# Phase two of a linear-attention and FP4 feed-forward kernel: one gate/up PSUM buffer given to a second transpose buffer, and a shorter scheduling window

### Which function is being tuned?

```python
xn = layernorm(x)
q, k, v = heads(xn @ Wq.T), heads(xn @ Wk.T), heads(xn @ Wv.T)
q, k = elu(q) + 1, elu(k) + 1
kv, ks = sum_n k v^T, sum_n k                # per head
attn = (q @ kv) / max(q . ks, 1e-6)
local = conv3(xn) + conv_b
s = (attn + local) @ Wp.T + bp
def fp4_linear(a, w): return q4(a) @ q4(w).T # q4: FP4 per block of 16, scale max|a|/6
h = silu(fp4_linear(xn, w_gate)) * fp4_linear(xn, w_up)   # 1024 -> 2816
g = silu(fp4_linear(h, w_down))                           # 2816 -> 1024
out = x + s * g
```

### What was edited?

In phase two the third gate/up buffer psG3 goes, and psT2, a PSUM tile for four transposes, takes its place. The ring of gate/up buffers has two members instead of three, so every block's gate product goes to psG1 and its up product to psG2. The transposes of phase two go in groups of at most 4, alternately to psT and psT2, each group with its own eviction: 4 and 2 for a segment of 768, 4 for that of 512, 4 and 4 for the attention output. The transposes ahead of phase two stay as they were. The scheduling window of phase two is 8 tiles instead of 16.

```diff
         def transpose_group(src_ap_fn, nchunks, dst_t, dst_buf, loc_fuse=None,
-                            evac="V", dst_off=0, src_bufs=()):
+                            evac="V", dst_off=0, src_bufs=(), alt=False):
...
-            step = 4 if os.environ.get("KTS", "0") == "1" else KC
+            step = 4 if alt else KC
             for j in range(0, nchunks, step):
                 m = min(step, nchunks - j)
-                hf = (j // 4) % 2 if step == 4 else 0
+                hf = (j // 4) % 2 if alt else 0
+                pst = (psT if hf == 0 else psT2)
                 pb = f"psT{hf}"
                 for c in range(m):
-                    E("T", lambda e, jj=j + c, cc=4 * hf + c: e.transpose(
-                        psT[:, cc, :], src_ap_fn(jj), ident_b[:]),
+                    E("T", lambda e, jj=j + c, cc=c, p_=pst: e.transpose(
+                        p_[:, cc, :], src_ap_fn(jj), ident_b[:]),
                       reads=rsrc + ["ident", pb], writes=[pb])
...
-        psG3 = psa("psG3", [P, 512], F32)
+        psT2 = psa("psT2", [P, 4, P], BF16)
...
-        psGs = [(psG1, "psG1"), (psG2, "psG2"), (psG3, "psG3")]
+        psGs = [(psG1, "psG1"), (psG2, "psG2")]
...
-                    pg, ng = psGs[gctr[0] % 3]
-                    pu, nu = psGs[(gctr[0] + 1) % 3]
+                    pg, ng = psGs[gctr[0] % 2]
+                    pu, nu = psGs[(gctr[0] + 1) % 2]
                     gctr[0] += 2
...
-                                src_bufs=(f"hqA{sp2}", f"hqB{sp2}"))
+                                src_bufs=(f"hqA{sp2}", f"hqB{sp2}"), alt=True)
...
-                            xamb, loc_fuse=(locv, locb), src_bufs=("u20", "u21"))
+                            xamb, loc_fuse=(locv, locb), src_bufs=("u20", "u21"),
+                            alt=True)
...
             for j in range(NT):
-                if j % 16 == 0:
+                if j % 8 == 0:
                     em.begin_sched()
                 p2_tile(j)
-                if j % 16 == 15 or j == NT - 1:
+                if j % 8 == 7 or j == NT - 1:
                     em.end_sched()
```

More of the change, by code:

```diff
@@ L449, in transpose_group @@
                     if evac == "A":
-                        E("A", lambda e, jj=j + dst_off, mm=m, h_=hf: e.activation(
+                        E("A", lambda e, jj=j + dst_off, mm=m, p_=pst: e.activation(
                             dst_t[:, jj:jj + mm, :].rearrange("p c q -> p (c q)"),
-                            psT[:, 4 * h_:4 * h_ + mm, :].rearrange("p c q -> p (c q)"),
+                            p_[:, 0:mm, :].rearrange("p c q -> p (c q)"),
                             AF.Copy),
@@ L455, in transpose_group @@
                     else:
-                        E("V", lambda e, jj=j + dst_off, mm=m, h_=hf: e.tensor_copy(
+                        E("V", lambda e, jj=j + dst_off, mm=m, p_=pst: e.tensor_copy(
                             dst_t[:, jj:jj + mm, :].rearrange("p c q -> p (c q)"),
-                            psT[:, 4 * h_:4 * h_ + mm, :].rearrange("p c q -> p (c q)")),
+                            p_[:, 0:mm, :].rearrange("p c q -> p (c q)")),
                           reads=[pb], writes=[dst_buf], cost=160 + m * P)
@@ L461, in transpose_group @@
                     loc_t, loc_buf = loc_fuse
-                    E("V", lambda e, jj=j, mm=m, h_=hf: e.scalar_tensor_tensor(
+                    E("V", lambda e, jj=j, mm=m, p_=pst: e.scalar_tensor_tensor(
                         dst_t[:, jj:jj + mm, :].rearrange("p c q -> p (c q)"),
-                        psT[:, 4 * h_:4 * h_ + mm, :].rearrange("p c q -> p (c q)"), 1.0,
+                        p_[:, 0:mm, :].rearrange("p c q -> p (c q)"), 1.0,
                         loc_t[:, jj:jj + mm, :].rearrange("p c q -> p (c q)"),
```

### What does the profiler show before the change?

One profiled execution on the slowest core, in us unless ns is written; L12 is line 12 of the kernel. 1 busy time (PEld: TensorE's weight loads), 2 busy tenths in 40 slices (PEclk: granted clock), 3 DMA queues, 4 the chain that ended last, 5 costly groups with the idle time before them and its releaser, 6 DMA issues.

```text
span 3759.6 us, 41442 instructions; the slowest of 8 cores (3728.7 to 3759.6 us)
## 1 busy us (share of the span) xinstructions
PE 2250.7 (60%) x11664; PEld 1135.6 (30%) x11664; DVE 2431.1 (65%) x4363; ACT 935.7 (25%) x1372; POOL 1774.0 (47%) x1431
## 2 busy tenths in 40 slices
PE   0444454524554444067777776777777777777776
PEld 0232233323332222023333333333333333333332
DVE  3887877778778887056565565656556556565665
ACT  1433344244433332111111111111111111111111
POOL 1555555545555555044444444444444444444443
PEclk9766667666666666567777778776678877778677
DMA  5222221121222211700001000010000000001000
GB/s 165 67 74 62 71 70 57 62 79 62 73 68 65 71 48 56 246 31 26 29 26 32 29 26 28 26 34 26 29 28 26 29 31 26 29 26 34 26 12 23
DMA packets 71747, 190.39 MB, mean 51 GB/s; under 512 B 9345, under 2 KB 16305, under 8 KB 71522
## 3 DMA queue, kind: packets, MB, share of 16 engines
q1 hardware_dynamic: 38418, 83.66, 7.1%
q0 software_dynamic: 16976, 57.95, 4.8%
q10 hardware_dynamic: 16128, 46.14, 4.1%
HBM read 127.95 MB, written 59.77 MB: 50 GB/s over the span
## 4 chain that ended last, share of the span: by engine, by line
PE 29%; DVE 24%; issue 19%; POOL 11%; DMA 11%; ACT 5%; DVEq 1%; POOLq 0%; ACTq 0%; SPq 0%
PE psG L880 8%; PE psDown L928 7%; PE psG L885 6%; PE psDown L981 4%; DVE u2am L373 3%; DVE bscale L358 3%; DVE u2am L377 2%; POOL qv L368 2%; DMA qv<-wpT 2%; DVE u2am L380 2%; PE psT L445 2%; DMA qv<-x 2%; POOL xhq L396 2%; DMA qfm_d<-qfm_s 2%; POOL u2am L393 2%
## 5 line engine op out<-in xcount | busy, mean ns | idle before, releaser
L880 PE MATMUL psG<-wgT_q,xqr 128*128 128x512 bf16 (+1 forms) x1792 | 599.4, 401 | 90.8 <-DVE hB L899 70.5
L885 PE MATMUL psG<-wuT_q,xqr 128*128 128x512 bf16 (+1 forms) x1792 | 547.6, 392 | 67.0 <-DVE fA L896 66.1
L368 POOL TENSOR_TENSOR qv<-qv,brs 128x512 f32<-128x512 f32 (+2 forms) x264 | 317.6, 1211 | 416.9 <-DVE brs L366 354.9
L928 PE MATMUL psDown<-wdT_q,hqloc 128*128 128x512 bf16 x1408 | 439.2, 464 | 54.8 <-ACT hqloc L450 54.5
L393 POOL TENSOR_TENSOR u2am<-u2am,u 128x768 bf16<-128x768 bf16 (+1 forms) x128 | 202.1, 1579 | 464.1 <-DVE u2am L380 460.0
L445 PE MATMUL psT<-ident_b,wqchunk 128*128 128x128 bf16 x528 | 98.3, 299 | 402.6 <-POOL wqchunk L396 244.7
L893 ACT ACTIVATE fA<-psG 128x512 f32<-128x512 f32 (+1 forms) x224 | 112.7, 503 | 731.3 <-POOL loc L865 385.9
L688 PE MATMUL psV<-xnfm_s,wC 128*128 128x128 bf16 x2048 | 268.4, 259 | 28.6 <-DVE v_tm L677 28.0
L880 PEld LDWEIGHTS psG<-wgT_q,xqr 128*128 128x128 bf16 x1792 | 198.8, 113 | 280.7 <-issue 246.8
L373 DVE TENSOR_SCALAR u2am<-qv 128x512 bf16<-128x512 f32 (+2 forms) x264 | 163.2, 619 | 185.4 <-POOL qv L368 180.5
L388 POOL TENSOR_TENSOR u2am<-u2am,wqchunk 128x512 bf16<-128x512 bf16 (+1 forms) x136 | 176.9, 1316 | 222.8 <-DVE u2am L380 221.6
(11 more groups left out here) (144 smaller groups left out, 4574.7 us busy)
## 6 DMA issues: line engine op xcount, KB each, us to landing
x_sb<-x ACTq DMA_DIRECT2D x32, 512.0 KB, 3.5
qv<-x ACTq DMA_DIRECT2D x32, 512.0 KB, 3.4
out<-qv SPq DMA_DIRECT2D x64, 256.0 KB, 2.0
wstage<-wg SPq DMA_DIRECT2D x22, 512.0 KB
wstage<-wu SPq DMA_DIRECT2D x22, 512.0 KB
xnfm_d<-xnfm_s POOLq DMA_DIRECT2D x32, 256.0 KB, 2.4
xqfm_d<-xqfm_s POOLq DMA_DIRECT2D x32, 256.0 KB, 2.7
qfm_d<-qfm_s POOLq DMA_DIRECT2D x32, 256.0 KB, 2.6
```

Source lines behind the costliest of these rows:

```text
L368: lambda e: e.tensor_tensor(qvp.rearrange("p (b k) -> p b k", k=16), qvp.rearrange("p (b k) -> p b k", k=16), rs_b, ALU.mult), qb + [rb], qb),
L880: e.matmul(p_[:, 0:w_], xqv[:, k_, :], wgT_q[:, k_, a_:a_ + w_], start=(k_ == 0), stop=(k_ == KC - 1))),
L885: e.matmul(p_[:, 0:w_], xqv[:, k_, :], wuT_q[:, k_, a_:a_ + w_], start=(k_ == 0), stop=(k_ == KC - 1))),
L928: E("T", lambda e, l_=lc, g_=gk, h_=half, q_=hql: e.matmul(psDown[:, h_ * 512:(h_ + 1) * 512], q_[:, l_, :], wdT_q[:, g_, h_ * 512:(h_ + 1 ...
```

### What were the times without the change?

| | before |
|---|---|
| time, median of 2 runs | 3753.89 us (3741.89 to 3765.89) |
| the profiled execution's own time | 3761.1 us |
| span of its slowest core (core 3) | 3759.6 us |
| PE, DVE, ACT, POOL busy, whole span | 60%, 65%, 25%, 47% |
| in the stretch 1800 to 3700 us: PE, DVE, ACT, POOL busy | 1406.6, 1127.5, 339.1, 861.1 us of 1900 |
| TensorE's granted clock in that stretch | 0.75 of full speed |

### What was expected?

Phase two was taken as bound by TensorE's fixed order. Added waits less shorter evictions, 2.5 us over 32 tiles, gave 80 us, 96 us with the edges, taken as 75 us: 3829 us, range 3725 to 3930 us.

### Did it help?

The edit cost 1.2% of the run time.

| | before | after |
|---|---|---|
| time, median | 3756.91 us (10 runs, 3741.89 to 3765.89) | 3797.77 us (11 runs, 3791.46 to 3809.53) |
| ratio, 95% interval | | 1.0117 [1.0099, 1.0135] |
| span of the profiled slowest core | 3759.6 us (core 3) | 3805.7 us (core 7) |
| 1800 to 3700 us: PE, DVE, ACT, POOL busy | 1406.6, 1127.5, 339.1, 861.1 us | 1380.6, 1058.4, 353.3, 840.7 us |
| granted clock in that stretch, that core | 0.75 | 0.75 |

The changed kernel is 1.2% slower, about 44 us by the ratio. The two slowest cores had the same granted clock in phase two, so the clock does not make the difference between them.

A forecast was written before the change was run, and what follows sets the result against it.

The forecast's parts named there:

- the main cause: Gate/up buffers, two instead of three: while tanh waits for the convolution, TensorE prepares two products instead of three; 2 us a tile.
- The class held to be the likeliest: Whole kernel: slower by over 2%, chance 0.48, against 0.42 for within 2% and 0.1 for faster by over 2%.
- Another 2 us for the three places where a block of 256 follows one of 512.: Gate/up products in phase two: another 2 us a tile where 256 directly follows 512; down matmuls fill the other places.
- The shorter evictions, 1.5 us a tile.: Transpose evictions: perhaps half of the 47.2 us wait before down matmuls and of attention's 39.1 us goes; 1.5 us a tile saved.
- Two more window edges, 16 us.: Phase two scheduling windows: an edge stretches its tile to 76.0 us against 68, so two more cost about 16 us.
- "TensorE gets some back", 21 us.: TensorE's other waits, shared with GpSimd and VectorE: fewer stalls there, so 75 us is taken instead of 96 us.

### Why was the prediction right in direction and where its sum went wrong?

The forecast was 3829 us, slower for the lost buffer, in a range of 3725 to 3930 us; the kernel took 3797.77 us. The sign, the main cause and its price were right. The class held to be the likeliest, slower by over 2%, did not come: the change cost 1.2%. The path was wrong, as the forecast added up waits of TensorE as if that engine set the time. Of its other terms one cost nothing that the runs resolve, one was three times too large, and one was right only taken alone.

**The main cause.** Each tile's hidden columns are made in seven blocks, and the second block is the 256 columns behind the first 512. With three gate/up buffers TensorE has the gate product of the second block ready while GpSimd's convolution still holds the tiles that tanh writes; with two it can only start that product after the convolution and the first block's tanh and multiplication. The second tanh then comes 4.19 us behind the first, not 2.33 us, and GpSimd's first scaling of the quantization waits 8.1 us, not 6.5 us. Quantization is a serial chain from there through all four segments, and the next tile's convolution starts only behind the tile's end, so the delay of 1.7 us adds up over the 32 tiles: 1.7 x 32 = 54 us, of 62 us measured for two buffers alone (3811.94 against 3750.10 us). Giving only the second block of each tile the third buffer back restored the old time (3754.62 against 3751.96 us, ratio 0.9997 [0.9975, 1.0018]); giving it to all blocks but the second left 3805.43 us. The prediction put 2 us a tile on this step, and that size was right, though it is a delay of the quantization and not a wait added to TensorE's time.

**"Another 2 us for the three places where a block of 256 follows one of 512."** This step failed. The waits exist, but off the chain: the kernel with the third buffer at the second block alone idles 169 to 180 us in 1900 ahead of its gate and up products where the kernel before idles 115 to 120 us (cores with a granted clock of 0.75 to 0.78), and takes the same time. One of these three places is the second block itself, which the step counted twice. That the tile does not follow TensorE's work is seen within one execution of the kernel with the third buffer at all blocks but the second. On two of its cores TensorE was busy for 1401 and 1406 us of 1900 at a granted clock of 0.75, on four others for 1288 to 1298 us at 0.84 to 0.85, some 4 us less a tile, and a tile took 68.0 to 68.1 us on the former and 67.6 to 67.9 us on the latter.

**The shorter evictions, 1.5 us a tile.** Mis-sized, and for the wrong reason. The split saved 14 us, 0.45 us a tile, on top of two buffers (3797.63 against 3811.94 us). The wait for a segment's eviction, which was to shrink by half, grew from 47.2 us to 87.7 us in 1900, since two evictions back to back take 1.13 us where one took 0.81 us. The wait of the projection grew too, 39.1 to 43.4 us. With two buffers and only the attention's transposes split the kernel took 3809.43 us, so the segments' split carries 12 of the 14 us. The traces place most of them in the last eight down matmuls of a tile, which take 2.9 to 3.1 us with the segments' split at a granted clock of 0.63 to 0.69, and 3.4 to 3.5 us without it at 0.51 to 0.53. Why the split raises the clock there is open.

The Trainium skill, "Perfetto Trace Analysis", section "Optimizing Scalar/DVE Operations", says that breaking up instructions may let work complete sooner where ScalarE or VectorE is not saturated but causes bubbles on other engines, and that each instruction carries an overhead. The trace agrees with the overhead (0.81 to 1.13 us for the same six chunks). The time fell by 12 us, but not at the bubble that was split, which grew.

**Two more window edges, 16 us.** Alone they cost 15 us (3765.31 against 3750.10 us, ratio 1.0034 [1.0010, 1.0057]), though not as the prediction has it, which took a tile away from the edges for 68 us: such tiles took 66.0 to 66.6 us before. The edge tiles take 72 to 77 us, and the others become shorter. On top of the other two parts the edges add 9 us between the first and the last store, and nothing that the timed runs resolve (1.0117 against 1.0116): the tiles between them take 67.2 to 67.4 us in place of 67.3 to 67.9 us.

**"TensorE gets some back", 21 us.** The refund was taken for TensorE's other stalls; what was really not paid is the second term above. That it brought the sum nearer to the result was luck. The measured sum, store to store, is 57 us for the buffer, 20 us off for the split and 9 us for the edges, 46 us; the timed result is about 44 us.

### What carries over to other kernels?

The third buffer was worth what it let TensorE prepare during the longest blockade of its consumers, since what waited there headed a serial chain; so look for that one place and give it the buffer. Totals of waits on the busiest engine do not price a change: of two kernels here, that with 192 us of such waits in 1900 was 51 us faster than that with 155 us. Splitting an eviction did not shorten the wait behind it here, where no work came between the parts and the consumer needed both.

The Trainium skill, "Perfetto Trace Analysis", section "Optimization Strategy", says that the same gap repeated on the engine that should be saturated can mean that there is too little SBUF or PSUM for the next tile. Such gaps repeat on TensorE at the gate and up products of every tile here. A third buffer at one block took 1.7 us off a tile; the gaps at the six other blocks repeated as well and cost nothing that the timed runs resolve (ratio 0.9997 [0.9975, 1.0018]).

### What was not expected of the hardware?

A profile of each kernel would suggest that two buffers raise TensorE's clock: in 1800 to 3700 us it was 0.85 to 0.86 on all eight cores with two buffers alone, against 0.75 on the slowest core before, where the matmuls of the gate product took 365 and 400 ns on average. Most of that is not the kernel. In the same execution of the kernel before two other cores were granted 0.84, and their gate matmuls took 370 ns. Over the whole span, 13 of the 27 executions of the kernel before that were timed beside the experiments had all eight cores at 0.77 to 0.78 and took 3743 to 3755 us, and nine had a core below 0.73 and took 3756 to 3774 us.

At its highest the clock over the whole span was 0.78 with two buffers alone (3811 to 3819 us) and 0.79 with the third buffer at the second block only (3747 to 3753 us), so a higher clock came with the slow kernel and with a fast one, and it does not tell them apart. What it is worth depends on what it speeds up. With the third buffer at the second block, tiles took 65.8 to 66.0 us on the cores at 0.85 to 0.86 and 66.7 us on those at 0.76 to 0.78; in the changed kernel they took 67.2 to 67.3 us at 0.83 to 0.84 and 67.4 us at 0.75.
